# One change to a transformer-block kernel: the projection with tokens on the partitions, batch 0 ahead of attention, batch 1 inside it

## The chip, the cores and the metric

The kernel runs on one core of a Trainium2 chip. The metric is the device time of one execution in microseconds (us). A core has five engines, each with its own in-order instruction stream: PE (TensorE, matmuls and transposes; its weight loads are listed apart as PEld), DVE (VectorE), ACT (ScalarE), POOL (GpSimd) and SP (SyncE, which here issues DMAs). They meet only at semaphores. SBUF is the on-chip memory, PSUM the eight banks that PE writes its results to.

## The reference, cut to what matters

```python
# x: (2, 2048, 256) f32; w_qkv: (256, 768); 16 heads of 16
xn = _layernorm(x)
qkv = (xn @ w_qkv).reshape(B, S, 3, H, Dh)            # q, k, v: (B, H, S, Dh)
q = _layernorm(q, q_gamma, q_beta)                    # per token and head, over 16 numbers
k = _layernorm(k, k_gamma, k_beta)
att = softmax(einsum('bhsd,bhtd->bhst', q, k) / sqrt(Dh))
out = einsum('bhst,bhtd->bhsd', att, v) ... @ w_proj
x = x + _layernorm(out)
x = x + _layernorm(moe(_layernorm(x)))                # router, top 2 of 8 experts, one shared expert
```

The change touches the first layer norm, the projection to q, k, v with its two inner norms, and attention. The output projection and the experts stay as they are.

## The kernel before, in words

There are 4096 tokens in 32 tiles of 128; x stays in SBUF throughout. Four blocks run one after the other, and between them all engines meet.

`setup` (L115) loads x in four chunks of 8 tiles and w_qkv, takes the mean of every head out of the q and k columns of the weights on DVE, and computes mean and reciprocal deviation of all 32 tiles (bn_stats, bn_aggr, then a square root on ACT and a Newton step). It also works out `guard`, a bound on the logits; after the block all engines load it and branch (a general path, not taken with these inputs, lies behind that branch).

`project_qkv` (L234) goes over 16 groups of 256 tokens. For each: DVE normalises x (L425), PE turns it (L308), ACT copies it out (L371), PE makes q and k with **channels on the partitions** (L332, eight matmuls of 256 columns, two PE instructions each since they are f32) and v with tokens on the partitions (L341). The variance per head needs a sum over partitions, so ACT squares q and k (L381), copies them (L382), PE multiplies the squares by a 0/1 matrix (L351), ACT and DVE take the inverse root for all 256 tokens (L364, L441 to L447), PE spreads it back over the partitions with the gains (L319), and DVE multiplies (L456). ACT and DVE split each result into a high and a low f16 part (L397 to L464), and SP stores q, k (`QT`, `KT`) and v (`VF`) to DRAM (L479 to L487).

`attention` (L527) runs 16 rounds r (`Fori`, the first peeled), each for two heads of one batch: rounds 0 to 7 are batch 0, rounds 8 to 15 batch 1. A round has 64 steps s, 32 per head. The helper `pipelined` writes out, for each step, the stages that are due, each with its lag:

- PE `scores` (L580, lag 0): two f16 matmuls side by side in the two halves of the rows, 1024 scores per partition, into one of three score buffers `sc`; it waits until the exponential of about three steps before has read that buffer.
- ACT `exponentials` (L619): one instruction of 1024 columns, into one of 8 buffers `pr`.
- PE `values` (L596, lag 4, odd steps only): the f32 product with V, for two steps at once, four matmuls side by side in four column groups, into `acc[head]`.
- at the end of a head DVE copies `acc` out (L634), PE turns it (L607, lag 7), DVE keeps it in `O` (L642). There are two `acc` banks, and the turned result goes back into the same bank. The three `sc` take six banks, so all eight are in use.

SP `load` (L558) issues, for each head, 16 DMAs of K and Q (L519, L520) and one of V (L565) once the buffer of the head before last is free: the first head of round r+1 when the first head of round r is done (step 36 of round r), the second when round r is done.

## Time and profile before

| what | value |
|---|---|
| time, median of 3 runs | 1903.52 us (1900.91 to 1903.75) |
| the profiled execution: its own time | 1905.01 us |
| its span from first to last instruction | 1903.3 us (1.7 us lie around it) |
| PE busy in the span | 1712.9 us (90%) |
| ACT busy | 1250.1 us (66%) |
| DVE busy | 475.3 us (25%) |
| granted TensorE clock, mean | 0.969 of full speed |
| stage: opening, up to the first projection work | 0 to 33 us |
| stage: projection | 33 to 182 us |
| stage: attention, loads issued until its last copy | 182.4 to 1140 us |
| stage: output projection, router, experts | 1140 to 1903 us |

Times in the rows below are in us from the start of the span. Busy time of PE counts a matmul from its start to its modelled end, so neighbouring matmuls overlap. A wait is idle time of an engine before an instruction, given to what released it last.

### The profile page before, as it was taken

How to read it: one execution, taken by the hardware profiler on the slowest of the kernel's cores; microseconds unless marked ns; L12 is line 12 of the kernel's file. 1: busy time of each engine (PE TensorE's matmuls, PEld its weight loads, DVE VectorE, ACT ScalarE, POOL GpSimd, SP SyncE). 2: the span in 40 equal slices, each digit the busy share in tenths (PEclk: the TensorE clock that was granted, in tenths of full speed). 3: DMA queues.
4: the chain of work that ended last, by engine and by line, in shares of the span. 5: the costliest groups of instructions: out<-in, count | busy, mean ns of one | idle time of the engine just before them, and what ended most of it. 6: DMA issues, size and time to landing. Idle time of an engine off the chain costs nothing. (4 is left out here: it accounts for less than half of the span.)

```text
span 1903.3 us, 31658 instructions
## 1 busy us (share of the span) xinstructions
PE 1712.9 (90%) x9784; PEld 745.2 (39%) x9785; DVE 475.3 (25%) x1309; ACT 1250.1 (66%) x1591; POOL 194.3 (10%) x332
## 2 busy tenths in 40 slices
PE   2996899999999999999999987789999999999994
PEld 1784112212122122121221215656666666666652
DVE  5886000000000000000000007837111111111278
ACT  1664899999999999999999983323222222222241
POOL 0000000000000000000000001210222222221273
PEclk9998899999999999999999997779999999999998
DMA  3333101111011111110111105141111111111253
GB/s 113 111 132 126 52 23 45 32 34 44 23 43 37 29 44 29 37 44 22 44 35 32 44 3 218 56 144 39 45 46 45 47 44 44 44 47 47 83 163 113
DMA packets 119006, 114.42 MB, mean 60 GB/s; under 512 B 47912, under 2 KB 102448, under 8 KB 118960
## 3 DMA queue, kind: packets, MB, share of 16 engines
q1 hardware_dynamic: 111136, 91.32, 15.6%
q0 software_dynamic: 7824, 22.55, 3.9%
q8 instruction: 21, 0.34, 0.1%
q14 instruction: 25, 0.20, 0.0%
HBM read 77.12 MB, written 36.70 MB: 60 GB/s over the span
## 5 line engine op out<-in xcount | busy, mean ns | idle before, releaser
L619 ACT ACTIVATE pr<-sc 128x1024 f32<-128x1024 f32 x1024 | 940.6, 1331 | 12.3 <-PE sc L580 11.5
L596 PE MATMUL acc<-pr,V 128*32 128x512 f32 x4096 | 546.7, 606 | 0.0
L580 PE MATMUL sc<-Q,K 64*128 64x512 f16 x2048 | 387.0, 387 | 81.6 <-ACT pr L619 17.6
L580 PEld LDWEIGHTS sc<-Q,K 64*128 64x128 f16 x2048 | 94.6, 92 | 638.2 <-ACT pr L619 613.5
L634 DVE COPY acc_sb<-acc 128x512 f32<-128x512 f32 x32 | 22.1, 692 | 861.1 <-PE acc L596 861.1
L1773 PE MATMUL Y<-W,hT 128*128 (+1 forms) x832 | 197.2, 380 | 1.6 <-DVE O L1872 1.1
L1749 PE MATMUL GP<-W,xsT 128*128 (+1 forms) x416 | 197.6, 598 | 0.0
L1753 PE MATMUL UP<-W,xsT 128*128 (+1 forms) x416 | 195.9, 593 | 0.0
L1825 ACT ACTIVATE hT<-HT 128x512 f32<-128x512 f32 x104 | 62.1, 597 | 163.8 <-PE HT L1762 163.8
L1773 PEld LDWEIGHTS Y<-W,hT 128*128 128x128 f32 x832 | 149.9, 190 | 18.9 <-issue 2.9
L1819 ACT ACTIVATE h<-GP 128x512 f32<-128x512 f32 x104 | 62.1, 597 | 132.0 <-PE GP L1749 131.9
L1359 POOL TENSOR_TENSOR x<-x,y 128x1024 f32 x8 | 19.7, 2462 | 1213.3 <-ACT y L1336 1213.3
L1857 DVE TENSOR_TENSOR h<-h,UP 128x512 f32<-128x512 f32 x104 | 71.5, 687 | 280.6 <-PE UP L1753 280.5
L1812 ACT ACTIVATE xsT<-XT 128x256 f32<-128x256 f32 x104 | 39.9, 383 | 140.7 <-PE XT L1730 140.7
L596 PEld LDWEIGHTS acc<-pr,V 128*32 128x32 f32 x4096 | 80.8, 108 | 127.7 <-issue 122.8
L1753 PEld LDWEIGHTS UP<-W,xsT 128*128 128x128 f32 x416 | 79.3, 191 | 100.3 <-issue 100.3
L1749 PEld LDWEIGHTS GP<-W,xsT 128*128 128x128 f32 x416 | 71.5, 192 | 50.6 <-issue 50.5
L1762 PEld LDWEIGHTS HT<-ident,h 128*128 128x128 f32 x416 | 51.8, 140 | 60.2 <-issue 53.3
L1689 POOL DMA_INDIRECT xs<-XN,unit_ids x72 | 70.8, 984 | 23.0 <-issue 22.7
L1866 DVE COPY ys<-Y 128x256 f32<-128x256 f32 x88 | 37.4, 425 | 121.6 <-PE Y L1773 121.5
L1762 PE MATMUL HT<-ident,h 128*128 128x128 f32 x416 | 62.6, 273 | 4.8 <-DVE h L1857 4.8
L1706 POOL DMA_INDIRECT O<-YS,rows x64 | 63.0, 985 | 19.8 <-issue 19.2
(189 smaller groups left out, 1076.5 us busy)
## 6 DMA issues: line engine op xcount, KB each, us to landing
K<-KT SPq DMA_DIRECT2D x256, 64.0 KB, 2.1
YS<-ys SPq DMA_DIRECT2D x88, 128.0 KB, 1.7
VF<-V SPq DMA_DIRECT2D x16, 512.0 KB, 3.4
Q<-QT SPq DMA_DIRECT2D x256, 32.0 KB, 1.8
V<-VF SPq DMA_DIRECT2D x32, 256.0 KB, 2.8
W<-in_L_ffn_w SPq DMA_DIRECT2D x16, 512.0 KB, 11.4
x<-in_L_attn_x SPq DMA_DIRECT2D x4, 1024.0 KB, 10.8
KT<-KP SPq DMA_DIRECT2D x16, 256.0 KB, 2.4
```

The lines of the kernel that those rows point to most:

```text
L580: ins = pe.matmul(sc[SC[s]][:, j * QC:(j + 1) * QC], K[head][rows, k * P:(k + 1) * P], Q[head][rows, c * QC:(c + 1) * QC], start=True, sto ...
L596: ins = pe.matmul(acc[head][i * VZ:(i + 1) * VZ, :], V32[head][:, k, :], pr[(s - HALVES + 1 + c) % NP][:, j * QC:(j + 1) * QC], start=(k = ...
L619: nc.scalar.activation(pr[s % NP][:], sc[SC[s]][:], ACT.Exp, scale=LOGIT).then_inc(exp_done, 1)
L1689: pool.indirect_dma_start(out=xs[s][:], out_offset=None, in_=dr["XN"], in_offset=bass.IndirectOffsetOnAxis(ap=unit_ids[s][:], axis=0)).the ...
L1706: pool.indirect_dma_start(out=got[kind][:, j, t, :], out_offset=None, in_=dr["YS"], in_offset=bass.IndirectOffsetOnAxis(ap=rows[kind][:, j ...
L1749: ins = pe.matmul(GP[s % 2][:], xsT[s % 2][:, k, :], W1[:, e, k, :], start=(k == 0), stop=(k == KD - 1))
L1753: ins = pe.matmul(UP[s % 2][:], xsT[s % 2][:, k, :], W3[:, e, k, :], start=(k == 0), stop=(k == KD - 1))
L1762: ins = pe.transpose(HT[:, m, :], h[s % 2][:, m * P:(m + 1) * P], sb["ident"][:])
L1773: ins = pe.matmul(Y[:], hT[s % 2][:, m, :], W2[:, e, m, :], start=(m == 0), stop=(m == KH - 1))
L1819: nc.scalar.activation(h[s % 2][:], GP[s % 2][:], ACT.Silu).then_inc(silu_done, 1)
L1825: nc.scalar.activation(hT[s % 2][:], HT[:], ACT.Copy).then_inc(hT_ready, 1)
L1857: v.tensor_tensor(h[s % 2][:], h[s % 2][:], UP[s % 2][:], ALU.mult).then_inc(h_done, 1)
```

## The change

`setup` and `project_qkv` become one block, `project_first`, that takes only batch 0 (8 groups). x comes in chunks of 2, 6, 8 and 16 tiles; statistics are computed for the first three, chunk by chunk, and projection starts behind the first. POOL normalises x. q and k of a group are now made with **tokens on the partitions** (four matmuls of 512 columns), so that a head's variance is a sum along the free dimension: ACT squares both, DVE sums (1024 numbers per partition), takes the inverse roots of 64 numbers per partition and multiplies q and k out of PSUM. Then PE turns the result (8 transposes), ACT applies gain and bias with a scale per partition, and the split into f16 parts and the stores follow as before. The matmuls for variance and spreading are gone. The `guard` branch now comes after the projection of batch 0.

In `attention`, batch 1 is projected in rounds 0 to 7, one group of 256 tokens per round, by PE and DVE alone (DVE first computes the statistics of batch 1; the inverse roots are a bit-pattern start and three Newton steps on DVE). The PE work is set among the steps: turning x at step 10, one q/k matmul of 512 columns after the scores of steps 14, 18, 22 and 26, two v matmuls of 256 columns at steps 30 and 34, four transposes at 43 and 47. Its PSUM bank `side` is the second `acc` bank, so there is one `acc` now, the turned heads go through `side` too, and the turn comes one step later (lag 8). SP stores v, q and k of the group behind the load for the second head, and so before the load for the next round. The first load of round 8 waits for all these stores. Rounds 8 to 15 have no such work.

```diff
--- before.py
+++ after.py
@@ constants, helpers @@
+FIRST_GROUPS = GROUPS1 // B
+MAGIC = 0x5F3759DF
...
+def inverse_root(link, v, half, out, tmp):
+    link(v.tensor_scalar(out.bitcast(I32), half.bitcast(I32), 1, None, ALU.arith_shift_right))
+    link(v.tensor_scalar(out.bitcast(I32), out.bitcast(I32), -1, MAGIC, ALU.mult, ALU.add))
+    link(v.tensor_scalar(half, half, -0.5, None, ALU.mult))
+    for _ in range(3):
+        link(v.tensor_tensor(tmp, out, out, ALU.mult))
+        link(v.tensor_tensor(tmp, tmp, half, ALU.mult))
+        link(v.scalar_tensor_tensor(out, tmp, 1.5, out, ALU.add, ALU.mult))
+def second_stats(v, link, sb):
+    first = TILES // B
+    for t in range(first):
+        ins = v.bn_stats(sb["bn"][:, t, :], sb["x"][:, first + t, :])
+    link(ins)
+    for t in range(first):
+        ins = v.bn_aggr(sb["mv"][:, first + t, :], sb["bn"][:, t, :])
+    link(ins)
+    link(v.tensor_scalar(sb["half_ve"][:], sb["mv"][:, first:, 1], EPS, None, ALU.add))
+    inverse_root(link, v, sb["half_ve"][:], sb["rs"][:, first:], sb["square"][:])
+def project_first(nc, dr, sb):
...
+        CHUNKS = ((0, 2), (2, 8), (8, NT), (NT, TILES))
...
+            for c, (lo, hi) in enumerate(CHUNKS):
+                for b in range(lo // NT, (hi - 1) // NT + 1):
+                    sp.dma_start(sb["x"][:, lo:hi, :], xb[:, lo:hi, :]).then_inc(x_loaded[c], 16)
...
+            pipelined(sp, ROUNDS, STEPS, [(3, store_qk), (1, store_v32)], peel=ROUNDS)
...
+            def norm_x(r, s):
+                g = r * STEPS + s
+                pool.wait_ge(x_stats, part(g) + 1)
+                wait(pool, xT_psum, g - 1)
+                for t in range(G1):
+                    tile = g * G1 + t
+                    ins = pool.tensor_scalar(xn[s][:, t, :], sb["x"][:, tile, :], nm[:, tile:tile + 1],
+                                             sb["rs"][:, tile:tile + 1], ALU.add, ALU.mult)
+                ins.then_inc(xn_ready, 1)
+            pipelined(pool, ROUNDS, STEPS, [(0, norm_x)], peel=ROUNDS)
...
+            def qk(r, s):
+                g = r * STEPS + s
+                pe.wait_ge(xT_ready, g + 1)
+                if g == 0:
+                    pe.wait_ge(w_centred, 1)
+                for t in range(G1):
+                    wait(pe, qn_done, G1 * (g - 2) + t + 1)
+                    for k in range(KD):
+                        ins = pe.matmul(QK[s][:, t, :], xT[s][:, k, t * P:(t + 1) * P], sb["wqkv"][:, k, 0:2 * D],
+                                        start=(k == 0), stop=(k == KD - 1))
+                ins.then_inc(qk_psum, 1)
...
+            pipelined(pe, ROUNDS, STEPS, [(0, turn_x), (3, turn_qk), (1, qk), (1, values), (0, turn_rows)],
+                      peel=ROUNDS)
...
+            pipelined(act, ROUNDS, STEPS, [(0, take_x), (2, roots), (3, scale), (3, high), (1, square), (1, take_v),
+                                           (0, later_roots)], peel=ROUNDS)
...
+            def variances(r, s):
+                g = r * STEPS + s
+                nl.start(g)
+                v.wait_ge(sq_done, g + 1)
+                nl(v.tensor_reduce(hv[:], sq[s][:].rearrange("p t (h d) -> p (t h) d", d=DH), AX.X, ALU.add))
+                v.tensor_scalar(hm[:], hv[:], -0.5 / DH, -0.5 * EPS, ALU.mult, ALU.add)
+                v.tensor_scalar(he[s][:], hv[:], 1.0 / DH, EPS, ALU.mult, ALU.add).then_inc(var_ready, 1)
+            def normalise(r, s):
+                g = r * STEPS + s
+                v.wait_ge(var_ready, g + 1)
+                v.wait_ge(root_done, g + 1)
+                nl(v.reciprocal(hy[:], hroot[s][:]))
+                nl(v.tensor_tensor(ht[:], hy[:], hy[:], ALU.mult))
+                nl(v.tensor_tensor(ht[:], ht[:], hm[:], ALU.mult))
+                nl(v.scalar_tensor_tensor(hf[:], ht[:], 1.5, hy[:], ALU.add, ALU.mult))
+                wait(v, tq_psum, 2 * (g - 1))
                 for t in range(G1):
+                    f = hf[:, t * 2 * H:(t + 1) * 2 * H].unsqueeze(2).to_broadcast([P, 2 * H, DH])
+                    v.tensor_tensor(qn[s][:, t].rearrange("p (h d) -> p h d", d=DH),
+                                    QK[s][:, t].rearrange("p (h d) -> p h d", d=DH), f, ALU.mult).then_inc(qn_done, 1)
...
+            x_statistics(0)
+            centre_w()
+            x_statistics(1)
+            gain_rows()
+            bound()
+            x_statistics(2)
+            pipelined(v, ROUNDS, STEPS, [(2, variances), (4, low), (2, normalise), (0, between)], peel=ROUNDS)
...
@@ attention @@
+        acc = ctx.enter_context(nc.psum_tensor("acc", [P, QC], F32))
+        side = ctx.enter_context(nc.psum_tensor("side", [P, QC], F32))
+        turned = side[:].rearrange("p (q n) -> p q n", n=P)
+        side_x = side[:].rearrange("p (k n) -> p k n", k=KD)
+        side_v = side[:].rearrange("p (t n) -> p t n", t=G1)
...
+        PARTS = 6
+        TURN = LAG + 4
+        X_AT, QK_AT, V_AT, TQ_AT = 10, ((14, 18), (22, 26)), (30, 34), (43, 47)
...
+                if isinstance(r, int) and r == FIRST_ROUNDS and s == 0:
+                    sp.wait_ge(stored2, 48 * FIRST_ROUNDS)
...
-            pipelined(sp, ROUNDS, 2, [(0, load)], peel=1)
+            def store(r, s):
+                if s != 1:
+                    return
+                g = FIRST_GROUPS + r
+                sp.wait_ge(part_taken, PARTS * r + 4)
+                sp.dma_start(dr["VF"][:, g], V2[:].rearrange("p h t w -> p h (t w)")).then_inc(stored2, 16)
+                sp.wait_ge(lo2_done, 2 * r + 2)
+                for h, name in ((0, "QT"), (1, "KT")):
+                    sp.dma_start(dr[name].rearrange("(m p) (g n) -> g p m n", p=P, n=GT1)[g],
+                                 HL[:, h].rearrange("p i m n -> p (i m) n")).then_inc(stored2, 16)
+            pipelined(sp, FIRST_ROUNDS, 2, [(0, load), (0, store)], peel=1)
+            pipelined(sp, ROUNDS, 2, [(0, load)], start=FIRST_ROUNDS, peel=1)
...
-                    wait(pe, out_done, r * GR + head - 1)
+                    wait(pe, acc_out, r * GR + head)
...
+                wait(pe, out_done, g)
+                if beside and s == GS - 1:
+                    pe.wait_ge(part_taken, PARTS * r + 4)
+                elif beside:
+                    pe.wait_ge(part_taken, PARTS * (r + 1))
...
+            def turn_x(r, s):
+                if s != X_AT:
+                    return
+                pe.wait_ge(xn2_ready, r + 1)
+                wait(pe, out_done, GR * r)
+                for t in range(G1):
+                    for k in range(KD):
+                        ins = pe.transpose(side_x[:, k, t * P:(t + 1) * P], xn[:, t, k * P:(k + 1) * P],
+                                           sb["ident"][:])
+                ins.then_inc(part_psum, 1)
+            def project_qk(r, s):
+                for t in range(G1):
+                    for k in range(KD):
+                        if s == QK_AT[t][k]:
+                            if k == 0:
+                                pe.wait_ge(part_taken, PARTS * r + 1 + t)
+                            ins = pe.matmul(side[:], xT[:, k, t * P:(t + 1) * P], sb["wqkv"][:, k, 0:2 * D],
+                                            start=(k == 0), stop=(k == KD - 1))
+                            if k == KD - 1:
+                                ins.then_inc(part_psum, 1)
+            def project_v(r, s):
+                for t in range(G1):
+                    if s == V_AT[t]:
+                        if t == 0:
+                            pe.wait_ge(part_taken, PARTS * r + 3)
+                        for k in range(KD):
+                            ins = pe.matmul(side_v[:, t, :], xT[:, k, t * P:(t + 1) * P],
+                                            sb["wqkv"][:, k, 2 * D:3 * D], start=(k == 0), stop=(k == KD - 1))
+                        if t == G1 - 1:
+                            ins.then_inc(part_psum, 1)
+            def turn_qk(r, s):
+                for h in range(2):
+                    if s == TQ_AT[h]:
+                        if h == 0:
+                            pe.wait_ge(qk2_ready, r + 1)
+                            pe.wait_ge(out_done, GR * r + 1)
+                        else:
+                            pe.wait_ge(part_taken, PARTS * r + 5)
+                        for m in range(KD):
+                            for t in range(G1):
+                                ins = pe.transpose(side_x[:, m, t * P:(t + 1) * P],
+                                                   qk[:, t, h * D + m * P:h * D + (m + 1) * P], sb["ident"][:])
+                        ins.then_inc(part_psum, 1)
+            pipelined(pe, FIRST_ROUNDS, STEPS, [(0, scores), (LAG, values), (TURN, turn_beside), (0, turn_x),
+                                                (0, project_qk), (0, project_v), (0, turn_qk)], peel=1, drain=False)
+            pipelined(pe, ROUNDS, STEPS, [(0, scores), (LAG, values), (TURN, turn_alone)], start=FIRST_ROUNDS, peel=1)
...
+            second_stats(v, Link(v, stats2_link), sb)
...
+            nl = Link(v, norm2_link, 14)
+            def norm_x(r, s):
+                if s != X_AT - 4:
+                    return
+                g = FIRST_GROUPS + r
+                for t in range(G1):
+                    tile = bass.ds(g * G1 + t, 1)
+                    ins = v.tensor_scalar(xn[:, t, :], sb["x"][:, g * G1 + t, :], sb["mv"][:, tile, 0],
+                                          sb["rs"][:, tile], ALU.subtract, ALU.mult)
+                ins.then_inc(xn2_ready, 1)
+            def take_x(r, s):
+                if s != X_AT + 1:
+                    return
+                v.wait_ge(part_psum, PARTS * r + 1)
+                v.tensor_copy(xT[:], side_x).then_inc(part_taken, 1)
+            def take_qk(r, s):
+                for t in range(G1):
+                    if s == QK_AT[t][-1] + 1:
+                        v.wait_ge(part_psum, PARTS * r + 2 + t)
+                        v.tensor_copy(qk[:, t, :], side[:]).then_inc(part_taken, 1)
+                        v.wait_ge(part_taken, PARTS * r + 2 + t)
+                        v.tensor_tensor(sq[:, t, :], qk[:, t, :], qk[:, t, :], ALU.mult).then_inc(sq2_ready, 1)
+            def normalise(r, s):
+                if s != QK_AT[-1][-1] + 2:
+                    return
+                nl.start(r)
+                v.wait_ge(sq2_ready, G1 * (r + 1))
+                nl(v.tensor_reduce(half[:], sq[:].rearrange("p t (h d) -> p (t h) d", d=DH), AX.X, ALU.add))
+                nl(v.tensor_scalar(half[:], half[:], 1.0 / DH, EPS, ALU.mult, ALU.add))
+                inverse_root(nl, v, half[:], factor[:], tm[:])
+                for t in range(G1):
+                    f = factor[:, t * 2 * H:(t + 1) * 2 * H].unsqueeze(2).to_broadcast([P, 2 * H, DH])
+                    q = qk[:, t].rearrange("p (h d) -> p h d", d=DH)
+                    ins = v.tensor_tensor(q, q, f, ALU.mult)
+                ins.then_inc(qk2_ready, 1)
+            def take_v(r, s):
+                if s != V_AT[-1] + 1:
+                    return
+                v.wait_ge(part_psum, PARTS * r + 4)
+                v.wait_ge(pads2_set, 2)
+                wait(v, stored2, 48 * r)
+                v.tensor_copy(V2[:, :, :, 0:DH].rearrange("p h t d -> p t h d"),
+                              side_v.rearrange("p t (h d) -> p t h d", d=DH)).then_inc(part_taken, 1)
+            def split_qk(r, s):
+                for h in range(2):
+                    if s == TQ_AT[h] + 1:
+                        v.wait_ge(part_psum, PARTS * r + 5 + h)
+                        wait(v, lo2_done, 2 * r + h)
+                        v.tensor_scalar(Y[:], side_x, sb["gcol"][:, 2 * h:2 * h + 1],
+                                        sb["gcol"][:, 2 * h + 1:2 * h + 2], ALU.mult, ALU.add).then_inc(part_taken, 1)
+                        v.wait_ge(part_taken, PARTS * r + 5 + h)
+                        v.tensor_copy(HL[:, h, 0], Y[:]).then_inc(hi2_done, 1)
+                        v.wait_ge(hi2_done, 2 * r + h + 1)
+                        v.tensor_tensor(HL[:, h, 1], Y[:], HL[:, h, 0], ALU.subtract).then_inc(lo2_done, 1)
+            heads = [(LAG + 1, take), (TURN + 1, keep)]
+            pipelined(v, FIRST_ROUNDS, STEPS, heads + [(0, norm_x), (0, take_x), (0, take_qk), (0, normalise),
+                                                       (0, take_v), (0, split_qk)], peel=1, drain=False)
+            pipelined(v, ROUNDS, STEPS, heads, start=FIRST_ROUNDS, peel=1)
...
@@ build @@
+            project_first(nc, dr, sb)
...
-            project_qkv(nc, dr, sb)
-        attention(nc, dr, sb)
+            attention(nc, dr, sb)
```

## Rows read from the trace of the kernel before

**Rows 1.** Busy time by stretch: PE, PEld, DVE, ACT, POOL; clock, DMA share, GB/s.
```profile
193.60:203.00 9.40, 8.51 (x40) 1.39 (x44) 0.00 (x0) 7.79 (x9) 0.00 (x0) 0.54 0.34 89
203.00:663.00 460.00, 429.40 (x3070) 91.95 (x3064) 17.00 (x30) 459.64 (x502) 0.00 (x0) 1.00 0.13 34
```
**Rows 2.** Attention, groups of instructions: busy, mean ns | idle before, its releasers.
```profile
L619 ACT ACTIVATE pr<-sc 128x1024 f32<-128x1024 f32 x1024 | 940.6, 1331 | 12.3 <-PE sc L580 11.5
L634 DVE COPY acc_sb<-acc 128x512 f32<-128x512 f32 x32 | 22.1, 692 | 861.1 <-PE acc L596 861.1
```
**Rows 3.** Timeline, steady attention, PEld: start, duration, count [idle before <-releaser].
```profile
457.45 0.10 PEld L580 LDWEIGHTS sc<-Q,K 64*128 64x128 f16 x2 [0.42 <-ACT pr L619]
458.77 0.10 PEld L580 LDWEIGHTS sc<-Q,K 64*128 64x128 f16 x2 [0.84 <-ACT pr L619]
459.28 0.10 PEld L580 LDWEIGHTS sc<-Q,K 64*128 64x128 f16 x2 [0.42 <-ACT pr L619]
```
**Rows 4.** Timeline, PE: a head is turned among the steps, and the pair behind it.
```profile
641.06 0.66 PE L607 MATMUL acc<-ident,acc_sb 128*128 128x128 f32 x4
641.65 0.39 PE L580 MATMUL sc<-Q,K 64*128 64x512 f16 x2
641.97 1.06 PE L596 MATMUL acc<-pr,V 128*32 128x512 f32 x8
643.50 1.07 PE L596 MATMUL acc<-pr,V 128*32 128x512 f32 x8
```
**Rows 5.** Timeline, a score matmul and the exponential that waited for it.
```profile
202.32 0.61 PE L580 MATMUL sc<-Q,K 64*128 64x512 f16 x4
202.75 1.94 ACT L619 ACTIVATE pr<-sc 128x1024 f32<-128x1024 f32 x2 [0.58 <-PE sc L580]
```
**Rows 6.** Timeline, from the statistics past the branch to the first projection matmuls.
```profile
27.85 0.19 DVE L112 TENSOR_TENSOR rs<-rs,tm 128x32 f32<-128x32 f32 x1
32.62 0.36 DVE L407 COPY brow<-gbf 128x128 f32<-128x128 f32 x2 [4.58 <-issue]
39.27 6.61 PE L332 MATMUL QK<-xnT,wqkv 128*128 128x256 f32 x16 [1.18 <-ACT xnT L371]
```
**Rows 7.** Timeline, PE over one steady projection group and the start of the next.
```profile
105.38 3.62 PE L332 MATMUL QK<-xnT,wqkv 128*128 128x256 f32 x16
108.84 1.89 PE L341 MATMUL VPS<-wqkv,xnT 128*128 128x256 f32 x8
113.50 3.62 PE L332 MATMUL QK<-xnT,wqkv 128*128 128x256 f32 x16
```
**Rows 8.** Timeline, the last store, the first load and the first scores.
```profile
179.14 0.51 SPq L487 DMA_DIRECT2D QT<-QP  x1
182.43 0.36 SPq L519 DMA_DIRECT2D Q<-QT  x1
189.80 0.42 SPq L565 DMA_DIRECT2D V<-VF  x1
193.61 1.46 PE L580 MATMUL sc<-Q,K 64*128 64x512 f16 x6 [17.19 <-DMA V<-VF]
```
**Rows 9.** Timeline, the opening: two of DVE's forms.
```profile
10.48 1.22 DVE L216 TENSOR_REDUCE wmean<-wqkv 128x64 f32<-128x1024 f32 x1 [1.34 <-DMA wqkv<-in_L_attn_w_qkv]
13.42 10.55 DVE L224 BATCH_NORM_STATS2 bn<-x 128x6 f32<-128x256 f32 x32
```
**Rows 10.** Timeline in the experts: two f32 matmuls of 512 columns (four PE instructions).
```profile
1402.43 1.88 PE L1749 MATMUL GP<-W,xsT 128*128 x4
1404.15 1.88 PE L1753 MATMUL UP<-W,xsT 128*128 x4
```
**Rows 11.** Timeline, SP: a head's load, first and last of its 17 issues.
```profile
462.96 0.32 SPq L519 DMA_DIRECT2D Q<-QT  x1
470.71 0.40 SPq L565 DMA_DIRECT2D V<-VF  x1
```
**Rows 12.** Timeline, the first products with V, at half the granted clock.
```profile
197.71 1.93 PE L596 MATMUL acc<-pr,V 128*32 128x512 f32 x8
```

595 lines of the change are left out of this document (289 added, 306 removed).

## The prediction

> **What bounds the kernel now.** I read the page's table of busy time first (PE 90%), then the busy time by stretch, because the stages have different limits. In attention ACT is busy 459.64 of 460.00 us while PE shows 429.40 [rows 1]. The grouped rows say the same: 1024 exponentials fill 940.6 us, 0.917 us each, and all of ACT's idle time there is 12.3 us, nearly all of it ahead of the first one [rows 2]. So the exponentials set the pace of that stage. A pair of steps takes 2 x 0.917 = 1.83 us, as the weight loads of the scores show (457.45 to 459.28) [rows 3]. PE waits once in the pair, with 0.42 us, for an exponential; the other score of the pair is issued as soon as the product with V lets it [rows 3].
>
> How much room has PE? The share of 93% says 30.6 us in 460, 0.12 us for a pair. The rows behind the turn of a head say more: there PE is late, and with nothing to wait for it goes from one product with V (641.97) to the next (643.50) in 1.53 us [rows 4]. The room is 1.83 - 1.53 = 0.30 us for a pair of steps, 0.59 for four, 76 us in the 256 pairs of rounds 0 to 7. The page "Perfetto Trace Analysis" of the Trainium skill (section "Identifying the Most-Contended Engine") says that busy time of matmuls is no good measure of PE's room, because pipelined instructions look other in the trace than they are; by that rule, the trace agrees: 0.30 us against 0.12.
>
> Ahead of attention nothing overlaps with it. The first scores start at 193.61 [rows 8]. A projection group costs 8.12 us (q/k of one group at 105.38, of the next at 113.50), and PE has no gap in it [rows 7].
>
> **The opening and the projection of batch 0.** This is what the change shortens; I work out when the first scores start.
> - DVE's work ahead of its first group. x now comes with 2 tiles first, so the statistics start after some 4 us instead of 13.42 [rows 9] (estimate: the first transfer is a quarter as long). DVE then has, as before, the centring of the weights (1.22 for its sum [rows 9], two products of 512 at 0.69 [rows 2], 0.2 for the scaling: 2.8 us), 16 of the 32 tiles (10.55 us for 32 [rows 9], so 5.3, and 1.1 for aggregating), and small links of 0.19 [rows 6] each: 8 in each of three chunks with ACT's root among them (2.2 us each), and 18 for the bound and gains (4 us). Sum 4 + 2.8 + 6.4 + 6.6 + 4 = 23.8; some of it overlaps, so 22.5, between 20 and 27.
> - The first group's q and k are ready earlier, but they can only be normalised when DVE is there: sum of 1024 (1.22 [rows 9]), two products of 512 (1.4), some eight small ones (1.7): 4.3 us, to 26.8. From there each next group follows.
> - PE per group: q and k 4 x 0.86 (two matmuls of 512 columns take 1404.15 - 1402.43 = 1.72 us) [rows 10] = 3.45, v as before 1.8 [rows 7], three times four transposes at 0.59 [rows 4] = 1.8. Sum 7.05, with switches 7.35, against 8.12. DVE per group: the 4.3 and two products of 512 for the low parts, 5.9 us; ACT: 4096 columns at 0.9 ns [rows 2] and overheads, 5 us. POOL's two scalings of 256 numbers have no row; anything under 7 us is hidden, and it costs nothing then. PE is the bound: six groups x 7.35 = 44 us, plus 3 us because the first eight q/k matmuls took 6.61 us [rows 6] where later ones took 3.62 [rows 7]. To 74.
> - Its tail is serial: square, sum, root, product, turn, gain, split, about 8 us from the last v matmul, to 82 for the last store's issue. From the last store (179.14) to the first load (182.43) 3.3 us pass as before [rows 8]; the branch now stands here, 32.62 - 28.04 = 4.6 us [rows 6]; then 11.2 us of loads (182.43 to 193.61) [rows 8]. First scores at 82 + 3.3 + 4.6 + 11.2 = 101, between 95 and 112. **Saved: 92.5 us**, between 82 and 99.
>
> DVE's statistics of batch 1 (6.4 us and some 13 links, 9 us) lie beside the 11.2 us of loads. If that cover were gone, the normalising at step 6 would wait, and PE at step 10.
>
> **Attention, rounds 0 to 7.** Per round PE gets 4 q/k matmuls of 0.86, 4 v matmuls of 0.45 and 12 transposes, 1.8: 7.05 us, 56 us in all, less than the 76. But it is not spread evenly. Going from scores to a full-width instruction and back costs 0.32 (641.65 to 641.97) where two scores in a row cost 0.22, the rest of the 1.53 [rows 4]; so a q/k matmul costs 0.96, v 1.0. Six come at a distance of four steps, which repay 0.59. How late may PE be? A score is issued when the exponential three steps before ends. Two exponentials, 1.83 us, are then still to run, and 0.43 us pass from a score to its exponential (202.32 to 202.75) [rows 5]; the second score of a pair follows 1.32 us behind, of which 0.92 are covered. About 0.85 us of lateness stays unseen; beyond that ACT stands still. My ledger for a round: 0.45 left over from turn and x, then +0.37 or +0.41 six times, less 0.85: 2.0 us lost. The single `acc` lets the next head's first product start only when the copy (0.69 [rows 2]) is done: 1.89 us behind the last one instead of 1.53, which takes a repayment, 0.06; the turn at step 39 comes while PE is late, 0.3. Sum 2.4 us a round, 19 us for eight. Bounds: 0 if the lateness is borne (below 0 is excluded: nothing speeds the exponentials), 35 if every instruction costs twice its switch and the ledger starts full.
>
> **SP's queue.** The stores stand ahead of the load for the next round. Before, that load was issued from step 36; now it waits for the low parts of k. PE turns at step 47, 43 + 2 = 45 us into the round, DVE needs 0.69 and twice 0.7 (47.3), two stores are issued (48.3), then 16 loads in 7.75 (462.96 to 470.71) [rows 11] and V's landing, 3.8 us behind its issue (189.80 to 193.61) [rows 8]: 59.9, while PE wants it at 58.7 and bears 0.85. So 0 to 1 us a round, 0.3 taken, 2 us in all; with each piece a little longer 20 us. Behind this wait stands only the next load. Round 8 waits for the stores to land too, some 2.4 us more: 2 us. **Attention: +23 us**, between 4 and 45.
>
> The table load of ACT, POOL's constants and the code after 1140 us stay hidden or unchanged.
>
> **Sum.** 1905.0 - 92.5 + 23 = 1835.5 for the profiled execution. It stood 1.5 us above the median of the runs, so 1834 us.
>
> **Rivals.**
> - *PE takes the work without loss* (0.20): the total room, 76 against 56 us, speaks for it, the clustering from step 14 to 34 against it. Attention +3: 1903.5 - 92.5 + 3 = 1814.
> - *The load for the next round comes late in every round* (0.13): if the split or the stores end 3 to 5 us later than I reckon, ACT stands still 3 to 5 us before each of rounds 1 to 8. Its own idle time ahead of the first score (17.19 us behind V) [rows 8] shows that nothing else hides it. +30 on the forecast: 1864.
> - *The clock falls in attention* (0.03), the one that ends slower: the granted clock was 0.54 in the stretch after the idle time before the first scores [rows 1], and a product with V took 1.93 us [rows 12] against 1.06 [rows 4]. At that speed a pair takes at least 3.1 us, +1.25. If the new waits let the clock fall, 74 of the 256 pairs at the low level use up the 92.5 us; all of them give 1903.5 - 92.5 + 320 = 2131. Against it: the waits I expect are under 2 us each.
> - *The opening is not shortened as said* (0.03): if DVE's order holds PE up in every group (order of waits in the eight written-out groups), a group costs 12 us instead of 7.35, +37: 1871.
> - *It does not do what it says* (0.01): if the side work were not run beside the exponentials but in stretches of its own, 56 us of PE and as much of DVE come back: within 0.2% of before.
>
> **How the numbers follow.** The forecast has 0.60, its own range is 1812 to 1856. 1808 to 1866 takes in the rival without loss and that of the late load; what is left out is 0.15 to 0.2. Faster by over 0.2% (3.8 us, about what a measurement of this kernel can tell from no change) are all but the last and the clock's: 0.96; same 0.01; slower 0.03.
>
> **What would show it.** The first scores at 101 us; PE without gaps in the projection at 7 to 7.5 us a group; in rounds 0 to 7 ACT idle before exponentials near steps 20 to 40 with PE's scores as releaser, 2 to 2.5 us a round; PE's wait for a V load at a round's start of 0 to 3 us; from round 8 on the old pace, and 763 us behind attention. Wrong would be: DVE, not PE, pacing the first groups; a q/k matmul among the steps that costs over 1.1 us; a load wait of several us; a granted clock under 1 after the first steps.

## The result and the profile after

The changed kernel takes **1845.57 us** (median; 1843.32 to 1846.56) where the kernel before took 1903.63 us (1900.91 to 1903.94) on the same chip: a ratio of 0.9696, with a 95% interval of 0.968 to 0.9713. The forecast was 1834.0, range 1808 to 1866. The saving is 58 us of the 69.5 forecast. The profiled execution has a span of 1844.8 us; before's was 1903.3.

The difference lies in two places, ahead of attention and in its rounds 0 to 7. The busy time by stretch, from the start to the first scores, through most of rounds 0 to 7, and through rounds 8 to 15 (columns as in [rows 1]: PE, PEld, DVE, ACT, POOL, then PE's clock, DMA share, GB/s):

```profile
0.00:100.80 100.80, 57.09 (x230) 37.13 (x231) 67.65 (x211) 41.75 (x69) 15.30 (x35) 0.87 0.47 150
110.00:575.00 465.00, 448.72 (x3108) 108.73 (x3100) 121.90 (x259) 444.94 (x473) 0.00 (x0) 1.00 0.18 48
575.00:1081.00 506.00, 468.12 (x3358) 101.91 (x3354) 25.60 (x45) 499.89 (x544) 0.00 (x0) 1.00 0.14 35
```

Attention begins at 100.8 us instead of 193.6 [rows 8]: 92.8 us saved. In it ACT is busy 444.94 of 465.00 us, where before it showed 459.64 of 460.00 [rows 1]; PE is the fuller engine now, at 448.72. In the last stretch ACT is nearly full again. The costliest groups of the page say what that costs:

```profile
L769 ACT ACTIVATE pr<-sc 128x1024 f32<-128x1024 f32 x1024 | 952.8, 1155 | 34.1 <-PE sc L668 32.8
L684 PE MATMUL acc<-pr,V 128*32 128x512 f32 x4096 | 546.4, 606 | 7.0 <-DVE acc_sb L785 6.2
```

The exponentials and the idle time ahead of them fill 952.8 + 34.1 = 986.9 us; before it was 940.6 + 12.3 = 952.9 [rows 2]. That is 34.0 us more: 21.8 us more of idle time, of which 32.8 us are now for PE's scores (11.5 before), and 12.2 us more of busy time. The busy part is the same loss: two exponentials of which the first had to wait fill 1.94 us [rows 5], where two in an unbroken row take 1.83. And 92.8 - 34.0 = 58.8, against a span shorter by 58.5 (1903.3 - 1844.8): the stretch behind attention has next to no share.

**Where in attention.** A round is 64 exponentials. Its length is read from DVE's copies of `acc`, of which every second one belongs to the same head of a round:

```profile
293.96 0.69 DVE L785 COPY acc_sb<-acc 128x512 f32<-128x512 f32 x1 [16.24 <-PE acc L684]
356.73 0.69 DVE L785 COPY acc_sb<-acc 128x512 f32<-128x512 f32 x1 [16.24 <-PE acc L684]
419.49 0.69 DVE L785 COPY acc_sb<-acc 128x512 f32<-128x512 f32 x1 [16.25 <-PE acc L684]
...
667.61 0.69 DVE L785 COPY acc_sb<-acc 128x512 f32<-128x512 f32 x1 [25.15 <-PE acc L684]
...
726.51 0.69 DVE L785 COPY acc_sb<-acc 128x512 f32<-128x512 f32 x1 [25.08 <-PE acc L684]
```

With side work a round takes 62.77 us, without it 58.90; before it took 58.8. The ends of the exponentials give the same lengths, and by them rounds 1 to 7 lose 3.9 to 4.0 us each and round 0 3.5, round 2 another 0.5, round 8 loses 1.0, and the others 0.1 each: 33 us. They also say at which steps: 0.57 us is lost at each of six places (around 16, 20, 24, 28, 32 and 36), 0.43 between 38 and 40, and 0.08 at the round's start.

### The profile page after: what moved, and what is told of

It reads as the page before. It is cut to its first block and busy times, and to the rows that moved or that the text cites. A ratio compares the mean times of both kernels' runs of the same rounds, so it can differ in the third digit from the quotient of the medians.

```text
span 1844.8 us, 30963 instructions
## 1 busy us (share of the span) xinstructions
PE 1680.7 (91%) x9530; PEld 698.9 (38%) x9531; DVE 518.2 (28%) x1464; ACT 1218.8 (66%) x1511; POOL 208.1 (11%) x354
## 5 line engine op out<-in xcount | busy, mean ns | idle before, releaser
L769 ACT ACTIVATE pr<-sc 128x1024 f32<-128x1024 f32 x1024 | 952.8, 1155 | 34.1 <-PE sc L668 32.8
L668 PE MATMUL sc<-Q,K 64*128 64x512 f16 x2048 | 366.3, 386 | 69.1 <-DMA V<-VF 24.5
L668 PEld LDWEIGHTS sc<-Q,K 64*128 64x128 f16 x2048 | 87.2, 93 | 576.7 <-ACT pr L769 520.9
L1980 PE MATMUL HT<-ident,h 128*128 128x128 f32 x416 | 62.9, 274 | 4.1 <-DVE h L2075 4.1
```

The lines of the kernel that those rows point to most:

```text
L668: ins = pe.matmul(sc[SC[s]][:, j * QC:(j + 1) * QC], K[head][rows, k * P:(k + 1) * P], Q[head][rows, c * QC:(c + 1) * QC], start=True, sto ...
L769: nc.scalar.activation(pr[s % NP][:], sc[SC[s]][:], ACT.Exp, scale=LOGIT).then_inc(exp_done, 1)
L1980: ins = pe.transpose(HT[:, m, :], h[s % 2][:, m * P:(m + 1) * P], sb["ident"][:])
```

## The experiments

Labels stand for kernels; "rounds" are rounds 0 to 7 of attention unless said otherwise. Times are medians of several executions; tq_late and tq_late_pool were executed once each. The kernel before, timed beside them each time, had medians of 1903.4 to 1904.1 us, so times of different experiments can be compared. The profile is one execution of each kernel.

**1. no_side: the same opening and the same single buffers, but nothing of batch 1 is projected in attention.** The kernel leaves that work out; its rounds 8 to 15 read the q, k and v of batch 0 once more.

```diff
-            pipelined(pe, FIRST_ROUNDS, STEPS, [(0, scores), (LAG, values), (TURN, turn_beside), (0, turn_x),
-                                                (0, project_qk), (0, project_v), (0, turn_qk)], peel=1, drain=False)
+            pipelined(pe, FIRST_ROUNDS, STEPS, [(0, scores), (LAG, values), (TURN, plain)], peel=1, drain=False)
...
-            pipelined(v, FIRST_ROUNDS, STEPS, heads + [(0, norm_x), (0, take_x), (0, take_qk), (0, normalise),
-                                                       (0, take_v), (0, split_qk)], peel=1, drain=False)
+            pipelined(v, FIRST_ROUNDS, STEPS, heads, peel=1, drain=False)
```

> Attention of the changed kernel with the projection of batch 1 taken out of rounds 0 to 7 (its stores too; rounds 8 to 15 read the q, k and v of batch 0, so the heads of batch 1 are not the reference's). One acc bank, the later turn and DVE's statistics stay. In the trace of the changed kernel a round without side work takes 58.9 us and one with it 62.8. Theory (PE's side work is the whole loss): every round 58.8 to 59.0, round 8 without its 1 us, so 1845.6 - 33 = 1813 us. Rival (the single acc bank and the later turn cost on their own in rounds 0 to 7): rounds 0 to 7 at 59.3 or more, 1817 us or more.

Measured: 1810.11 us (1809.49 to 1810.74), ratio 0.9505 (0.9486 to 0.9524). The copies of one head in two rounds:

```profile
308.75 0.69 DVE L784 COPY acc_sb<-acc 128x512 f32<-128x512 f32 x1 [24.43 <-PE acc L682]
...
367.65 0.69 DVE L784 COPY acc_sb<-acc 128x512 f32<-128x512 f32 x1 [24.43 <-PE acc L682]
```

58.90 us, within 0.1 us of the old pace. The single `acc` and the single turn buffer cost next to nothing when PE has no other work: 0.1 us a round. The medians differ by 1845.57 - 1810.11 = 35.5 us, the profiled executions by 37.1. By the ends of the exponentials 32.4 us of the 37.1 lie in attention; the rest stands where the two kernels have the same work (the first scores come at 98.74 instead of 100.79, and the stretch behind the last exponential takes 765.3 us instead of 767.9), so the side work itself costs some 32 us. The loss is not in the buffers that were given up, though PE waits 6.2 us in all for the copy in the changed kernel.

**2. all_first: both batches projected ahead of attention, in the new layout.**

```diff
-        NT = TILES // B
-        CHUNKS = ((0, 2), (2, 8), (8, NT), (NT, TILES))
+        NT = TILES
+        CHUNKS = ((0, 2), (2, 8), (8, 16), (16, TILES))
...
-        ROUNDS, STEPS = FIRST_GROUPS // 2, 2
+        ROUNDS, STEPS = GROUPS1 // 2, 2
```

> The new layout alone: all 16 groups projected with tokens on the partitions ahead of attention, nothing of it inside (one acc bank as in the changed kernel). Eight more groups at the 6.5 us that a group takes in the trace of the changed kernel are 52 us, DVE's statistics of 16 more tiles up to 6 us more where DVE is behind; attention is that of the kernel without side work, 33 us shorter. Theory (both parts pay: layout about 1.6 us a group, placement the rest): 1845.6 + 55 - 33 = 1868 us. Rival (the gain is the layout's, the placement gives back in attention what it saves ahead of it): 1848 us or less.

Measured: 1870.48 us (1868.9 to 1870.77), ratio 0.9819 (0.9803 to 0.9835). The first scores:

```profile
157.29 1.46 PE L670 MATMUL sc<-Q,K 64*128 64x512 f16 x6 [21.62 <-DMA V<-VF]
```

So of the 58 us, 33 come from the new block ahead of attention as a whole (tokens on the partitions, the smaller first transfer, POOL's scaling, one block in place of two; no run here parts these), and 25 from putting half of the projection beside the exponentials. That placement takes 157.29 - 100.79 = 56.5 us away and gives 32 back.

**3. odd: each piece of side work one step earlier, so behind a product with V and not between two scores.**

```diff
-        X_AT, QK_AT, V_AT, TQ_AT = 10, ((14, 18), (22, 26)), (30, 34), (43, 47)
+        X_AT, QK_AT, V_AT, TQ_AT = 9, ((13, 17), (21, 25)), (29, 33), (43, 47)
```

The reason for it stands in PE's rows of the changed kernel, four steps in round 4 (start, length; two scores are one `x4` where they follow each other):

```profile
365.88 0.39 PE L668 MATMUL sc<-Q,K 64*128 64x512 f16 x2
366.20 1.12 PE L728 MATMUL side<-wqkv,xT 128*128 128x512 f32 x2
367.26 0.39 PE L668 MATMUL sc<-Q,K 64*128 64x512 f16 x2
367.58 1.06 PE L684 MATMUL acc<-pr,V 128*32 128x512 f32 x8
368.58 0.61 PE L668 MATMUL sc<-Q,K 64*128 64x512 f16 x4
369.11 1.07 PE L684 MATMUL acc<-pr,V 128*32 128x512 f32 x8
370.11 0.39 PE L668 MATMUL sc<-Q,K 64*128 64x512 f16 x2
```

PE has no gap. The piece holds PE for 1.06 us (366.20 to 367.26), and it parts two scores, so that both pay the 0.32 us to a full-width instruction instead of 0.22 and 0.32: 1.06 + 0.32 - 0.22 = 1.16 us. Four steps take 370.11 - 365.88 = 4.23 us, where four exponentials take 3.67.

> The side pieces of PE one step earlier, x at 9, q/k at 13, 17, 21, 25, v at 29, 33, so that each stands behind a product with V and before the first scores of a pair, not between the two scores. Now a q/k piece adds 1.16 us to a pair (365.88 to 367.26 less the 0.22 of two scores in a row), the matmuls alone are 0.86. Theory (part of the 1.16 is the extra switch between half-row and full-width instructions, 0.10 as for the turns): a round shorter by 0.7 us, 1840 us. Rival (the extra is in the two weight loads of an isolated f32 matmul, wherever it stands): 1845 to 1846 us. Second rival (DVE's long normalise now delays the copy of acc at step 36): some 1849 us.

Measured: 1839.39 us (1838.9 to 1841.09), ratio 0.966 (0.9644 to 0.9676). The rounds went from 62.8 to 62.0. Each of the six stalls went from 0.57 to 0.46 and the loss behind step 37 from 0.43 to 0.13, while 0.23 came in behind the turn of x, now at step 9:

```profile
291.59 0.69 DVE L785 COPY acc_sb<-acc 128x512 f32<-128x512 f32 x1 [16.24 <-PE acc L684]
...
353.60 0.69 DVE L785 COPY acc_sb<-acc 128x512 f32<-128x512 f32 x1 [16.25 <-PE acc L684]
```

The extra switch is real and its price, 0.10 us a piece, is as read from the rows. It is a fifth of the loss, no more.

**4. tq_late and tq_late_pool: is the load for the next round late?** The first has the turns of q and k four steps later, the second as well, and POOL issues the stores, so that SP's queue holds only loads.

```diff
-        X_AT, QK_AT, V_AT, TQ_AT = 10, ((14, 18), (22, 26)), (30, 34), (43, 47)
+        X_AT, QK_AT, V_AT, TQ_AT = 10, ((14, 18), (22, 26)), (30, 34), (47, 51)
```

```diff
-            pipelined(sp, FIRST_ROUNDS, 2, [(0, load), (0, store)], peel=1)
+            pipelined(sp, FIRST_ROUNDS, 2, [(0, load)], peel=1)
...
+            for r in range(FIRST_ROUNDS):
+                g = FIRST_GROUPS + r
+                pool.wait_ge(part_taken, PARTS * r + 4)
+                pool.dma_start(dr["VF"][:, g], V2[:].rearrange("p h t w -> p h (t w)")).then_inc(stored2, 16)
...
```

> The two turns of q and k four steps later (47 and 51), so that the stores, and behind them the load for the next round, are issued 3.9 us later. Theory (the load of the changed kernel lands 1 to 2 us before PE wants it, and PE bears 0.85 us): rounds 1 to 7 begin with a wait of 1 to 2 us, +7 to +14 us in all. Rival (there is more margin than 4 us): no change, within 2 us.

> As tq_late (turns of q and k at 47 and 51), but POOL, idle in attention, issues the three stores of a group, so that nothing stands between SP's two loads of a round. tq_late took 1886 us: rounds 1 to 7 took 68.2 us in place of 62.8, with a wait for V's load of 3.6 us at the start of each and half-speed products behind it. Theory (the wait is SP's queue: the load stands behind the stores): the load goes out at step 36 again, rounds 1 to 7 are back at 62.8, only round 8 keeps some 5 us for the stores it must wait for, 1850 us. Rival (the late stores or their traffic delay the load themselves): 1880 us or more.

Measured, in one execution each: tq_late 1886.35 us, 40.8 above the changed kernel, with rounds of 68.2; tq_late_pool 1847.59, with rounds of 62.8 and a stall of 5.6 us ahead of round 8 alone, where the loads wait for the last stores. So the cause of tq_late's loss is SP's order, the stores ahead of the next load. Its size was not as expected (7 to 14 us); tq_late's rows at a round's start say why: SP's last load, the first scores, the exponentials and the next product, then the stretch around them:

```profile
368.73 0.39 SPq L636 DMA_DIRECT2D V<-VF  x1
371.80 1.04 PE L668 MATMUL sc<-Q,K 64*128 64x512 f16 x4 [3.23 <-DMA V<-VF]
372.52 1.94 ACT L769 ACTIVATE pr<-sc 128x1024 f32<-128x1024 f32 x2 [3.56 <-PE sc L668]
372.76 1.93 PE L684 MATMUL acc<-pr,V 128*32 128x512 f32 x8
371.00:376.00 5.00, 4.21 (x20) 0.67 (x24) 0.00 (x0) 2.50 (x3) 0.00 (x0) 0.50 0.02 4
```

The delay of four steps reaches the exponentials nearly whole, since the load had almost no margin: 3.6 us. Then PE, idle for 3.23 us, goes on at a granted clock of 0.50, the lower of its two levels (1.2 GHz): the product takes 1.93 us where it takes 1.07 above, and the next exponentials stand 1.09, 0.55, 0.34 and 0.1 us further. That is the rival of the falling clock, in small and once a round, and the load's delay is what starts it.

**5. spread and spread_fix: rounds 0 to 6 with the pieces six steps apart** (round 7 keeps odd's places, so that its stores are done in time; POOL issues the stores). spread_fix differs from spread in one step number.

```diff
-        X_AT, QK_AT, V_AT, TQ_AT = 10, ((14, 18), (22, 26)), (30, 34), (43, 47)
+        COMPACT = 9, ((13, 17), (21, 25)), (29, 33), (43, 47)
+        EVEN = 9, ((15, 21), (27, 33)), (43, 49), (55, 61)
```

```diff
                 def normalise(r, s):
-                    if s != QK_AT[-1][-1] + 2:
+                    if s != (38 if at is EVEN else QK_AT[-1][-1] + 2):
```

> As odd, stores on POOL, and in rounds 0 to 6 the side pieces over the whole round: x at 9, q/k at 15, 21, 27, 33, v at 43 and 49, turns at 55 and 61; round 7 keeps odd's places, since round 8 needs its result. In odd a piece and four steps lose 0.46 us, so a piece costs 0.59 + 0.46 = 1.05. A round then asks PE for 6 x 1.05 + 0.58 + 4 x 0.58 = 9.2 us beside its own work, and 32 pairs give back 0.295 each, 9.4 us. Theory (the loss is clustering, the room of a round just holds the work): rounds 0 to 6 at 59.0 to 59.5 us in place of 62.0, 1839.4 - 19 = 1820 us. Rival (each piece makes ACT stand still on its own, however far apart they are): rounds at 61 or more, 1833 us or more.

> spread with DVE's normalise of q and k behind the copy of acc (step 38) in place of ahead of it (step 35). spread lost 6.4 us once a round: its normalise, 5.5 us on DVE, stood ahead of the copy of the only acc bank, and PE's next product waited for that copy; another 0.3 us went at each of its pieces. Theory (both losses are apart): the 6.4 and about 0.8 behind it go, rounds 0 to 6 at 61.0 to 61.3, 1832 us. Rival (the single bank still waits, for other DVE work): rounds at 64 or more, 1852 us.

Measured: spread 1882.09 us (1880.82 to 1882.91), ratio 0.9883 (0.9866 to 0.9899), 62 us above what I expected; spread_fix 1835.98 (1834.72 to 1837.25), ratio 0.9641 (0.9624 to 0.9659). Rows of spread around the turn of a head, and the stretch behind:

```profile
345.29 1.29 DVE L847 TENSOR_TENSOR qk<-qk,factor 128x512 f32<-128x512 f32 x2
346.50 0.68 DVE L795 COPY acc_sb<-acc 128x512 f32<-128x512 f32 x1
347.24 1.94 PE L685 MATMUL acc<-pr,V 128*32 128x512 f32 x8 [5.88 <-DVE acc_sb L795]
...
349.84 1.94 ACT L779 ACTIVATE pr<-sc 128x1024 f32<-128x1024 f32 x2 [6.33 <-PE sc L669]
347.00:352.00 5.00, 4.76 (x26) 1.01 (x28) 0.19 (x1) 1.94 (x2) 0.00 (x0) 0.63 0.45 105
```

DVE is busy 28% of the span, and yet it stops everything: I had put its normalising at step 35, just ahead of step 37, where it must empty the single `acc`. The copy waits behind the chain of small operations, PE 5.88 us for the copy, ACT 6.33 us for PE, and the product comes back at 1.94 us, the lower clock again (0.63 granted from 347 to 352). With the normalising at step 38, behind the copy, the rounds fall from 68.3 to 61.2. The buffer that cost nothing in no_side costs 7 us a round when DVE's order is wrong.

What is left of the loss in spread_fix is 0.29 to 0.30 us at each q/k piece (0.24 at x, 0.58 around the first v piece at step 43, 0.30 at the second), though PE makes up 0.30 us in each pair of steps between them. PE's rows there:

```profile
311.35 1.06 PE L685 MATMUL acc<-pr,V 128*32 128x512 f32 x8
312.35 1.12 PE L732 MATMUL side<-wqkv,xT 128*128 128x512 f32 x2
313.40 0.60 PE L669 MATMUL sc<-Q,K 64*128 64x512 f16 x4
...
313.91 2.85 ACT L779 ACTIVATE pr<-sc 128x1024 f32<-128x1024 f32 x3 [0.19 <-PE sc L669]
```

A piece of 1.05 us with 0.30 lost at each says that the exponentials bear some 0.75 us of lateness (an estimate, 1.05 - 0.30). That asks for smaller pieces.

**6. fine: spread_fix with the q/k pieces halved to 256 columns and the two v pieces parted into their four matmuls, two to four steps apart** (in round 7 two steps apart throughout).

```diff
+        EVEN = 11, ((15, 19, 23, 25), (29, 31, 33, 35)), (43, 47, 51, 53), (57, 61)
```

> As spread_fix, but the f32 matmuls of q, k and v in pieces of 256 columns (12 pieces of some 0.5 us a round in place of 6 of 1.05), two to four steps apart over the whole round. Theory (ACT bears 0.85 us of lateness: a piece of 1.05 is over it however far the next is, one of 0.5 is not, and a round's room of 9.4 us holds the sum): rounds 0 to 6 at 59.0 to 59.6, round 7 at 61 to 62, 1820 us. Rival (smaller pieces cost more switches, each piece 0.65 or more): rounds at 60.5, 1828 us.

Measured: 1841.74 us (1840.33 to 1844.78), ratio 0.9672 (0.9658 to 0.9685), rounds of 61.9; with the opening of experiment 7 in it (fine_opening) 1840.04 (1839.38 to 1841.6). A half piece and the scores after it:

```profile
338.52 0.70 PE L747 MATMUL side<-wqkv,xT 128*128 128x256 f32 x2
339.15 0.61 PE L669 MATMUL sc<-Q,K 64*128 64x512 f16 x4
```

Half the columns take 0.63 us (338.52 to 339.15), 60% of the whole piece's 1.05: eight halves cost 5.04 us where four wholes cost 4.20. The stalls between steps 15 and 25 did go, but where pieces follow each other at two steps, 0.33 us a place came back (0.63 less the 0.30 that a pair repays), so halving gained nothing in the sum. And 1.22 us went at step 44, where spread_fix loses 0.46. That place is not for want of room on PE. Its rows:

```profile
391.25 1.29 DVE L849 TENSOR_TENSOR qk<-qk,factor 128x512 f32<-128x512 f32 x2
392.46 0.44 DVE L805 COPY O<-side 128x272 f32 x1
393.05 0.67 PE L747 MATMUL side<-wqkv,xT 128*128 128x256 f32 x2 [1.16 <-DVE O L805]
```

The first v piece needs the buffer `side`, in which the turned head lies until DVE has copied it to `O`, and DVE's normalising stands ahead of that copy. It begins 2.05 us behind the start of `acc`'s copy, in spread_fix 0.61, because the last q/k piece, which DVE must first copy and square, is at step 35 and not 33. PE waits so in seven rounds, 8.0 us in all; in spread_fix it never does. It is spread's fault once more, in the other single buffer, and the 0.76 us that it adds at step 44 are as much as the whole growth of the rounds (0.7). My expectation left out both: that halves cost more in all, and what DVE does ahead of its copy. A kernel with halves and DVE's order mended was not run.

**7. opening: group 1's turn of x behind group 0's projection.** In the changed kernel PE's first q/k matmuls stand behind the turn of group 1's x, and so behind the statistics of x's second chunk; and ACT's root for the third chunk stands behind that, with DVE waiting for it:

```profile
17.90 1.11 PE L304 MATMUL XP<-ident,xn 128*128 128x128 f32 x4 [7.51 <-POOL xn L271]
18.81 5.86 PE L317 MATMUL QK<-wqkv,xT 128*128 128x512 f32 x8
...
27.22 0.20 DVE L441 RECIPROCAL rs<-root 128x8 f32<-128x8 f32 x1 [3.22 <-ACT root L364]
...
28.16 1.21 DVE L493 TENSOR_REDUCE hv<-sq 128x64 f32<-128x1024 f32 x1
```

```diff
-            pipelined(pe, ROUNDS, STEPS, [(0, turn_x), (3, turn_qk), (1, qk), (1, values), (0, turn_rows)],
+            pipelined(pe, ROUNDS, STEPS, [(0, turn_x), (3, turn_qk), (1, qk), (1, values),
+                                          (0, lambda r, s: turn_x(r, s, True)), (0, turn_rows)],
                       peel=ROUNDS)
```

> The changed kernel with one step of the opening turned round: PE and ACT do x of group 1 behind q, k and v of group 0, in place of ahead. In the trace of the changed kernel the weights are ready at 10.7 us, but PE's first q/k matmul starts at 18.8, behind the turn of group 1, which waits for statistics; ACT's root for the third chunk stands behind that too, and DVE waits 3.2 us for it. Theory (this order holds up the whole row of groups): DVE's first sum 3 us earlier, first scores 3 to 5 us earlier, 1841 us. Rival (later groups are paced by what is behind, the gain is lost by the eighth group): 1845 to 1846 us.

Measured: 1842.71 us (1840.94 to 1843.67), ratio 0.968 (0.9664 to 0.9696). The same rows:

```profile
11.01 3.77 PE L319 MATMUL QK<-wqkv,xT 128*128 128x512 f32 x4 [0.69 <-ACT xT L376]
...
23.36 1.21 DVE L499 TENSOR_REDUCE hv<-sq 128x64 f32<-128x1024 f32 x1
```

PE begins 7.8 us earlier, DVE's pipeline 4.8 earlier, DVE's wait for the third root is 0.27 us instead of 3.22, and the first scores stand at 97.3 instead of 100.8. The medians are 2.9 us apart, but the ranges overlap.

The same order on top of spread (spread_opening) showed next to nothing: 1881.98 us against 1882.09, first scores at 100.2 against 101.2. On top of fine it is 1840.04 against 1841.74, scores at 101.1 against 101.9. The profiles of all kernels say how far such a difference can be trusted. Eight of them have the changed kernel's opening in their code, and their first scores stand between 98.74 (no_side) and 103.00 (spread_fix), 100.8 in the mean, with DVE's first sum at 25.96 to 28.83. The four with the turned order have them between 97.27 and 101.09, 99.8 in the mean, with DVE's first sum at 23.36 to 25.43. So DVE's earlier start is shown, by some 3 us; of it some 1 us arrives at the first scores in the mean, and that is less than the scatter of kernels with the same opening. The 3.5 us of the first pair are no measure of it, and where the scatter comes from is open.

> spread and opening together: if both gains stand and add, 1820 - 4 = 1816 us; if only one of them stands, as that one.

**8. last: spread_fix, this opening, and the last group of batch 1 stored by SP with its turns two steps earlier.**

```diff
-        COMPACT = 9, ((13, 17), (21, 25)), (29, 33), (43, 47)
+        COMPACT = 9, ((13, 17), (21, 25)), (29, 33), (41, 45)
...
-                    sp.wait_ge(stored2, 48 * FIRST_ROUNDS)
+                    sp.wait_ge(stored2, 48 * (FIRST_ROUNDS - 1))
+                    sp.wait_ge(stored3, 48)
```

> spread_fix (1836 us) with two repairs. First, the last group's stores are issued by SP again, behind its own loads, and its turns stand at 41 and 45: in spread_fix round 8 took 62.9 us in place of 58.9, with a wait for V's load of 2.2 us at its start and half-speed products behind, against 1.2 us in odd, where SP issues the stores. Second, the turned order of the opening. Theory (round 8 waits on the way from the last turn over stores and loads, and the opening's gain stands): round 8 at 60 or less, -3 us; first scores 1 to 3 us earlier, -2 us; 1831 us. Rival (round 8's wait is the round trip of stores and loads whoever issues them): 1834 us.

Measured: **1831.03 us** (1829.26 to 1832.37), ratio 0.9618 (0.9605 to 0.9631), the best of all here and 14.5 us under the changed kernel. Its exponentials:

```profile
L795 ACT ACTIVATE pr<-sc 128x1024 f32<-128x1024 f32 x1024 | 948.3, 1151 | 24.9 <-PE sc L685 22.6
```

948.3 + 24.9 = 973.2 us against 986.9. The stall ahead of round 8, 4 us in spread_fix, is gone (a round 8 of 58.9 against 62.9). The first scores stand at 100.67, 2.3 us ahead of spread_fix's and level with the changed kernel's; by the scatter above neither says what the opening gave here. 20 us of loss are left: 7 x 2.4 and 3.4 in round 7.

## Why the prediction was right, step by step

**The direction and the range** held, because the saving ahead of attention (92.8 us) was nearly three times the loss in it (34).

**What bounds attention, and PE's room.** Right. PE, without waiting, goes through four steps and a piece in 4.23 us = 2 x 1.53 + 1.16 + 0.01, so the room of 0.30 us a pair that I read behind the turn of a head [rows 4] is the true one. The share of busy time (0.12 us a pair) would have made this cycle longer still. The prediction says with it that pipelined instructions look other in the trace than they are; the rows bear out that the share was no measure of the room, and show no reason for it. The page "Perfetto Trace Analysis" of the Trainium skill (section "Optimization Strategy") says that where the most-contended engine changes over time, interleaving the regimes may help; by that rule, the trace agrees: all_first and the changed kernel differ by 25 us of the 58. That is what stays of 56.5 us when attention has taken 32 back.

**The opening.** First scores forecast at 101, measured at 100.79. The sum was right, its terms were not, and they cancelled; that is luck, and so is the last microsecond, since kernels with this same opening scatter over 4.3 us. DVE reached its pipeline at 28.16 and not at 22.5. PE's and ACT's order, which makes the root of the third chunk wait behind group 1, is 3.22 us of that (DVE's wait): I had costed DVE's chain alone and not the orders of the two engines that feed it. A group took 6.48 us (one group's q/k at 33.86, the next's at 40.33, no gap between) and not 7.35. Of the 0.87 us, 0.30 are the switches that I had added and that these rows don't show (four q/k matmuls take 3.43, as in a row of their own kind), and 0.49 are the twelve transposes, 1.31 us and not three times 0.59, which I had read from a turn among scores. Over six groups that is 5.2 us back. The last store was issued at 80.91 (forecast 82), the first load at 88.01, 7.1 us later (forecast 7.9), and the loads took 12.8 us (11.2). These are rows of the changed kernel:

```profile
33.86 3.60 PE L317 MATMUL QK<-wqkv,xT 128*128 128x512 f32 x8
37.29 1.89 PE L326 MATMUL VPS<-wqkv,xT 128*128 128x256 f32 x8
39.02 0.60 PE L304 MATMUL XP<-ident,xn 128*128 128x128 f32 x4
39.46 1.04 PE L349 MATMUL TQ<-ident,qn 128*128 128x128 f32 x8
40.33 1.02 PE L317 MATMUL QK<-wqkv,xT 128*128 128x512 f32 x2
...
80.91 0.51 SPq L244 DMA_DIRECT2D QT<-HL  x1
...
88.01 0.36 SPq L556 DMA_DIRECT2D Q<-QT  x1
...
100.79 1.46 PE L668 MATMUL sc<-Q,K 64*128 64x512 f16 x6 [22.98 <-DMA V<-VF]
```

DVE's statistics of batch 1 stayed hidden beside the loads, as said. POOL's two scalings took 1.1 to 2.1 us a group, far under the 7 that would have been hidden.

**The ledger of a round: this is the term that was mis-sized.** The mechanism is the one forecast, down to the steps: ACT idle near steps 16 to 40 with PE's scores as releaser. The price was 4.0 us and not 2.4, for two reasons. A q/k piece costs 1.16 us and not 0.96: I took 0.86 us for the matmul from two that follow others of their kind [rows 10], and it takes 1.06 between others (0.20 more); the 0.10 for switches was right. So each of six pieces adds 1.16 - 0.59 = 0.57 and not 0.37, which is what the ends of the exponentials show at each of the six places. And the 0.85 us of lateness that I let the six pieces use was gone by the first of them: an exponential already waits 0.04 us at step 12, ahead of the first q/k piece, so the turn and x, of which I had counted 0.45, had used it up, and 6 x 0.57 = 3.4 is lost in full. The 0.85 was not well founded either: its own terms give 1.00 (1.83 - 0.43 - 0.40), and spread_fix speaks for 0.75. With 0.43 behind step 37 (0.36 forecast) and 0.08 at the start the ledger gives 3.9, against 4.0 measured. Over eight rounds the mis-sized term makes 31 us (3.5 in round 0, 3.94 in each of the seven others) in place of 19: 12 us, the whole error of the forecast (11.6 us).

**The single `acc`.** Right at 0.36 us a turn: PE waits 20 times for the copy, 6.2 us in all and 0.4 at most. no_side shows that it costs next to nothing alone, spread that it is the place where a badly placed chain on DVE stops the kernel. I had named what the normalising at step 28 would delay only for its statistics, not for the copy.

**SP's queue.** Forecast V's load issued late by 0 to 1 us a round, and 2 us ahead of round 8. V's load was issued at 349.93 in the round of the rows above, and only round 2 shows it as a stall (0.7 us more); round 8 has 1.18. So 1.7 us of the 4 forecast. The rival of the late load did not happen, but tq_late shows how near it was: four steps of delay became 3.6 us of stall a round, and with what followed 41 us in all. Its price as I gave it, 3 to 5 us a round, lacked the clock.

**The other rivals.** PE taking the work without loss (1814) fell with the ledger; no_side, 1810.11, is that kernel. The clock stayed at 1.00 in attention from 110 us on, as the windows show. The opening's order did hold DVE up, but for the first groups and not in each. Side work in stretches of its own did not come either. Two of the signs of being wrong that I had named did come: "a q/k matmul among the steps that costs over 1.1 us", with 1.16, and DVE, not PE, pacing the first groups, with DVE's first sum at 28.16 where PE's q/k matmuls began at 18.81. The loss of a round, 4.0 us, lies outside the 2 to 2.5 that I had named for it.

**What stays open:** where the scatter of the first scores over 4.3 us comes from in kernels with the same opening, how much of the turned order's gain reaches them, and why a matmul of 512 columns takes 0.20 us more between other shapes.

## What to carry to other kernels

Work put beside a stage that another engine bounds is paid for in lateness, piece by piece, and not from the sum of the free time: add up for one cycle what PE needs with the piece (its length from rows where it stands among the same neighbours, not in a run of its kind), compare with what the other engine takes for that cycle, and see that no single piece is longer than the head start. Then list, for each buffer that lost its double, what stands ahead of the instruction that frees it on its engine, and list it again after each move (fine fell into it a second time); a lightly used engine with a wrong order cost more here than all of the added work. Where a stall lasts some microseconds, count what PE loses in clock behind it as well.

## What the hardware showed that I had not expected

- A stall inside attention cost more than itself. In tq_late PE was idle for 3.23 us, and the granted clock was 0.50 from 371 to 376; in spread it was idle for 5.88 us, and the clock was 0.63 from 347 to 352. Products with V took 1.93 and 1.94 us instead of 1.07, and another 2 us were lost in tq_late. The waits of 0.60 us in the changed kernel's round 2 and of 1.16 us in fine cost no clock: the scores and products behind them take their usual 0.61 and 1.06 to 1.07 us. The page "TensorE: Matmul & The Clock Gate" of the Trainium skill (section "Loop structure matters more than you think") warns of a long wait for a DMA between matmuls, after which TensorE runs at the lower of its clocks; by that rule, the trace agrees, and spread shows the same for a wait for another engine.
- The same float32 matmul of 512 columns takes 0.86 us behind others of its kind [rows 10] and 1.05 to 1.06 among scores and products; one of 256 columns takes 0.63 there, so halving a piece saves 0.42 us of 1.05. Four transposes take 0.59 us among scores [rows 4] and 0.44 among the projection's (39.02 to 39.46).
- Full-width instructions of different kinds follow each other without a visible switch (33.86 to 40.33, a group of the projection), but one that parts a pair of scores costs some 0.10 us more than one behind a product with V (odd: six stalls of 0.46 us instead of 0.57).
